# Last attention: normalised rows, their sum and the scale move to ScalarE; casts of the first mixture move to the beginning of a pair

### What is the reference?

```python
h = h + _L0_ffn_ref(_layernorm(h), ...)             # first mixture
h = h + _L1_attn_ref(_layernorm(h), Qw, Kw, Vw)     # last attention
h = h + _L1_ffn_ref(_layernorm(h), router_w, w1, w2)  # second mixture

def _layernorm(x, eps=1e-05):
    return (x - mean(x)) / sqrt(var(x) + eps)

def _L1_attn_ref(x, Qw, Kw, Vw):
    Q, K, V = x @ Qw, x @ Kw, x @ Vw
    scores = Q @ K.T / sqrt(256) + causal_mask
    return softmax(scores) @ V

def _L1_ffn_ref(x, ...):
    ...
    return combined + x      # x is the normalised row
```

### Which lines change?

In the last attention VectorE no longer writes `z` and `z3`: it makes a bias of one column (`less`, `less3` = -mean * rstd), and ScalarE computes the rows as rstd * h + bias. ScalarE also computes `base` = (1 + rstd) * h + bias, which was an addition on GpSimd. In ScalarE's body `z3` stands first, `base` between the copies of `qk` and `z3T`, and `z` last. The scale of the scores moves into the copy of `qk`, and the maximum is taken with its sign turned, so that the multiplication after it is gone. In the first mixture, VectorE casts the weights of the next pair before the products `hf` of this pair, each cast behind a wait for the hidden products `m0_h` of its expert; `target` is written later, and the wait for the store moves to it.

```diff
--- before.py
+++ after.py
@@ -1115,12 +1115,14 @@
             def mine_of(m, v, lap):
 
                 dve.wait_ge(S(f"m0_x{v}"), lap * 16 + 16)
-                dve.wait_ge(S(f"m0_stored{v}"), (lap + 1) * 16 * SC)
                 dve.scalar_tensor_tensor(mine[:, v], x[:, v, :, D:D + 2 * K0], order_f[:, bass.ds(m, 1)],
                                          x[:, v, :, D + 2 * K0:ROW], ALU.is_equal, ALU.mult).then_inc(S("m0_mine"), 1)
                 dve.wait_ge(S("m0_mine"), m + 1)
                 dve.tensor_reduce(found[:, v], mine[:, v].rearrange("p c (w n) -> p c w n", w=2), AX.X, ALU.add).then_inc(S("m0_found"), 1)
+
+            def places(m, v, lap):
                 dve.wait_ge(S("m0_found"), m + 1)
+                dve.wait_ge(S(f"m0_stored{v}"), (lap + 1) * 16 * SC)
                 dve.tensor_tensor(target[:, v], found[:, v, :, 1], k.spare[:], ALU.add).then_inc(S("m0_target"), 1)
             dve.wait_ge(S("m0_order_f"), 1)
             for v in range(2):
@@ -1129,6 +1131,10 @@
             with dve.Fori(0, count) as i:
                 for pair in range(TURN // 2):
                     both = [(i * TURN + v, v % 2, v) for v in (2 * pair, 2 * pair + 1)]
+
+                    for m, u, v in both:
+                        dve.wait_ge(S("m0_h"), m + 1)
+                        cast(u, (v + 2) % TURN, i * 2 + v // 2 + 1)
                     for m, u, v in both:
                         dve.wait_ge(S("m0_sg"), m + 1)
                         dve.tensor_tensor(hf[:, u], sg[:, u], bank[B_H + u][:, CAP0:2 * CAP0], ALU.mult).then_inc(S("m0_hf"), 1)
@@ -1136,9 +1142,9 @@
                         dve.wait_ge(S("m0_hh"), m + 1)
                         dve.tensor_tensor(hl[:, u], hf[:, u], hh[:, u].bitcast(F32), ALU.subtract).then_inc(S("m0_hl"), 1)
                     for m, u, v in both:
+                        places(m, v, i)
+                    for m, u, v in both:
                         lower(m + 2, u)
-                    for m, u, v in both:
-                        cast(u, (v + 2) % TURN, i * 2 + v // 2 + 1)
                     for m, u, v in both:
                         mine_of(m + 2, (v + 2) % TURN, i + (v + 2) // TURN)
 
@@ -1186,7 +1192,9 @@
         shares_of = k.shares[0:TOKENS * K0, :].rearrange("(q n) d -> q (n d)", n=K0)
         z, zT = sb("z", [P, 2, D], F32), sb("zT", [P, 2, KD, P], F32)
         qk, v = sb("qk", [P, 2, 2, KD, P], F32), sb("v", [P, 2, D], F32)
-        mx, shift = sb("mx", [P, 2], F32), sb("shift", [P, 2], F32)
+        shift = sb("shift", [P, 2], F32)
+
+        less, less3, more3 = (sb(n, [P, 2], F32) for n in ("less", "less3", "more3"))
         probs, total, recip = sb("probs", [P, 2, P], F32), sb("total", [P, 2], F32), sb("recip", [P, 2], F32)
         pT = sb("pT", [P, 2, P], F32)
         z3, z3T = sb("z3", [P, 2, D], F32), sb("z3T", [P, 2, KD, P], F32)
@@ -1205,7 +1213,7 @@
         B_ZT, B_QK, B_V, B_S, B_PT, B_O, B_Z3T, B_R = range(8)
         LOGITS, RANKS = slice(0, 2 * E1), slice(2 * E1, 4 * E1)
         DEPTH, FIRST, TURN = 6, 12, 4
-        scale = D ** -0.5
+        side_scale = D ** -0.25
         block = k.block
 
         def pair(t):
@@ -1306,7 +1314,14 @@
             act.preload_act_table(ACT.Exp)
 
             def body(at):
-                f, s, p, r, cc = at(1), at(2), at(3), at(4), pair(at(5))
+                a, f, s, p, r, cc = at(0), at(1), at(2), at(3), at(4), pair(at(5))
+                if r:
+                    r.made(act, S("la_less3"))
+                    r.before(act, S("la_z3T_turned"), 2)
+                    if r.const >= 2:
+                        act.wait_ge(S(f"la_stored{r.par}"), r.lap() * 16)
+                    act.activation(z3[:, r.par], k.h[:, r.t, :], ACT.Identity, bias=less3[:, r.par:r.par + 1],
+                                   scale=k.rstd[:, bass.ds(r.t, 1)]).then_inc(S("la_z3"), 1)
                 if p:
                     p.made(act, S("la_pT_turned"))
                     p.before(act, S("la_o"), 2)
@@ -1318,7 +1333,7 @@
                 if s:
                     s.made(act, S("la_shift"))
                     s.before(act, S("la_pT_turned"), 2)
-                    act.activation(probs[:, s.par], bank[B_S][:, 0:P], ACT.Exp, bias=shift[:, s.par:s.par + 1], scale=scale,
+                    act.activation(probs[:, s.par], bank[B_S][:, 0:P], ACT.Exp, bias=shift[:, s.par:s.par + 1],
                                    accum_out=total[:, s.par:s.par + 1]).then_inc(S("la_probs"), 1)
                 if cc:
                     cc.made(act, S("r1_centred"))
@@ -1327,8 +1342,13 @@
                 if f:
                     f.made(act, S("la_qk_projected"))
                     f.before(act, S("la_scores"), 2)
-                    act.copy(qk[:, f.par].rearrange("p n c q -> p (n c q)"), bank[B_QK][:]).then_inc(S("la_qk"), 1)
+                    act.activation(qk[:, f.par].rearrange("p n c q -> p (n c q)"), bank[B_QK][:], ACT.Copy, scale=side_scale
+                                   ).then_inc(S("la_qk"), 1)
                 if r:
+                    if r.const >= 2:
+                        act.wait_ge(S(f"la_out{r.par}"), r.lap() * 16)
+                    act.activation(base[:, r.par], k.h[:, r.t, :], ACT.Identity, bias=less3[:, r.par:r.par + 1],
+                                   scale=more3[:, r.par:r.par + 1]).then_inc(S("la_base"), 1)
                     r.made(act, S("la_z3T_turned"))
                     r.before(act, S("la_logits"), 2)
                     act.copy(z3T[:, r.par].rearrange("p c q -> p (c q)"), bank[B_Z3T][:, 0:D]).then_inc(S("la_z3T"), 1)
@@ -1336,6 +1356,11 @@
                     f.made(act, S("la_v_projected"))
                     f.before(act, S("la_o"), 2)
                     act.copy(v[:, f.par], bank[B_V][:, 0:D]).then_inc(S("la_v"), 1)
+                if a:
+                    a.made(act, S("la_less"))
+                    a.before(act, S("la_zT_turned"), 2)
+                    act.activation(z[:, a.par], k.h[:, a.t, :], ACT.Identity, bias=less[:, a.par:a.par + 1],
+                                   scale=k.rstd[:, bass.ds(a.t, 1)]).then_inc(S("la_z"), 1)
             steps(act, body, TILES, DEPTH, FIRST, TURN)
 
         @block.vector
@@ -1445,12 +1470,8 @@
 
             def scored(s):
                 s.made(dve, S("la_scores"))
-                s.before(dve, S("la_shift"), 2)
-                dve.tensor_reduce(mx[:, s.par:s.par + 1], bank[B_S][:, 0:P], AX.X, ALU.max).then_inc(S("la_max"), 1)
-                yield
-                s.made(dve, S("la_max"))
                 s.before(dve, S("la_probs"), 2)
-                dve.tensor_scalar(shift[:, s.par:s.par + 1], mx[:, s.par:s.par + 1], -scale, None, ALU.mult
+                dve.tensor_reduce(shift[:, s.par:s.par + 1], bank[B_S][:, 0:P], AX.X, ALU.max, negate=True
                                   ).then_inc(S("la_shift"), 1)
                 yield
 
@@ -1497,18 +1518,18 @@
                 if r:
                     r.made(dve, S("la_h_rstd"))
                     r.before(dve, S("la_base"), 2)
-                    if r.const >= 2:
-                        dve.wait_ge(S(f"la_stored{r.par}"), r.lap() * 16)
-                    dve.tensor_scalar(z3[:, r.par], k.h[:, r.t, :], k.mv[:, r.t, 0:1], k.rstd[:, bass.ds(r.t, 1)],
-                                      ALU.subtract, ALU.mult).then_inc(S("la_z3"), 1)
+                    dve.tensor_scalar(more3[:, r.par:r.par + 1], k.rstd[:, bass.ds(r.t, 1)], 1.0, None, ALU.add
+                                      )
+                    dve.tensor_scalar(less3[:, r.par:r.par + 1], k.mv[:, r.t, 0:1], k.rstd[:, bass.ds(r.t, 1)], -1.0,
+                                      ALU.mult, ALU.mult).then_inc(S("la_less3"), 1)
                 for chain in (adding, weighing, routing, adding, routing, weighing, routing, adding, routing, weighing, routing,
                               routing, weighing, routing, weighing):
                     next(chain, None)
                 if a:
                     a.made(dve, S("la_a_rstd"))
-                    a.before(dve, S("la_zT_turned"), 2)
-                    dve.tensor_scalar(z[:, a.par], k.h[:, a.t, :], k.mv[:, a.t, 0:1], k.rstd[:, bass.ds(a.t, 1)],
-                                      ALU.subtract, ALU.mult).then_inc(S("la_z"), 1)
+                    a.before(dve, S("la_z"), 2)
+                    dve.tensor_scalar(less[:, a.par:a.par + 1], k.mv[:, a.t, 0:1], k.rstd[:, bass.ds(a.t, 1)], -1.0,
+                                      ALU.mult, ALU.mult).then_inc(S("la_less"), 1)
                 for _ in routing:
                     pass
             steps(dve, body, TILES, DEPTH, FIRST, TURN)
@@ -1517,12 +1538,7 @@
         def _(pool):
             pool.wait_ge(S("m0_done"), 5)
             def body(at):
-                a, p, r, ww, w2 = at(0), at(3), at(4), pair(at(6)), pair(at(7))
-                if r:
-                    r.made(pool, S("la_z3"))
-                    if r.const >= 2:
```

(3 more changed lines are left out.)

### Where does the old version spend its time?

One profiled execution on the slowest core, in us unless ns is written; L12 is line 12 of the kernel. 1 busy time (PEld: TensorE's weight loads), 2 busy tenths in 40 slices (PEclk: granted clock), 3 DMA queues, 4 the chain that ended last, 5 costly groups with the idle time before them and its releaser, 6 DMA issues.

```text
span 710.0 us, 15776 instructions
## 1 busy us (share of the span) xinstructions
PE 586.0 (83%) x4993; PEld 511.3 (72%) x4993; DVE 482.2 (68%) x1556; ACT 370.3 (52%) x918; POOL 327.3 (46%) x340
## 2 busy tenths in 40 slices
PE   6789999999984577609988840899999999999993
PEld 5567777777753476508877720799999999999993
DVE  4854999999978768726889971466574846657461
ACT  4558888888861256603444320556282745628250
POOL 2210355554556336621376775425565456455504
PEclk9999999999975979958999955699999999999998
DMA  8997111000000356745457212143636345362502
GB/s 290 349 384 306 33 45 38 23 8 11 13 13 10 103 150 196 209 154 210 158 128 128 83 46 82 53 134 46 160 57 150 119 74 170 43 159 51 97 8 30
DMA packets 55879, 80.24 MB, mean 113 GB/s; under 512 B 14502, under 2 KB 44418, under 8 KB 53776
## 3 DMA queue, kind: packets, MB, share of 16 engines
q1 hardware_dynamic: 41744, 62.41, 28.4%
q0 software_dynamic: 14080, 17.15, 11.8%
HBM read 44.03 MB, written 42.32 MB: 122 GB/s over the span
## 4 chain that ended last, share of the span: by engine, by line
PE 56%; DVE 16%; issue 11%; DMA 6%; POOL 5%; ACT 4%; POOLq 1%; DVEq 1%; ACTq 0%; SPq 0%
PE psum L1657 17%; PE psum L1681 16%; DMA la_ac<-shares 3%; PE psum L449 2%; PE psum L542 2%; PE psum L468 2%; PE psum L1278 2%; PE psum L1696 2%; PE psum L1002 2%; POOL table L1539 1%; DMA shares<-m_yw,m_target 1%; PE psum L477 1%; PE psum L495 1%; DVE ha_q L785 1%; ACT ha_probs L571 1%
## 5 line engine op out<-in xcount | busy, mean ns | idle before, releaser
L1635 POOL DMA_INDIRECT out<-m_yw,m_slots x48 | 73.6, 1533 | 95.1 <-DVE m_yw L1791 83.1
L1681 PE MATMUL psum<-m_w2h,m_hh 128*128 128x256 f32 x320 | 92.4, 289 | 0.0
L820 POOL DMA_INDIRECT rows<-ha_row,ha_to x64 | 65.9, 1030 | 55.6 <-DVE ha_row L723 37.5
L1681 PE MATMUL psum<-m_w2h,m_hl 128*128 128x256 f32 x320 | 90.1, 281 | 0.0
L1681 PE MATMUL psum<-m_w2l,m_hh 128*128 128x256 f32 x320 | 89.8, 281 | 0.0
L1799 DVE TENSOR_TENSOR m_hl<-m_hf,m_hh 128x644 fp32r<-128x644 f32 x64 | 53.0, 828 | 40.7 <-ACT m_hh L1745 38.8
L1739 ACT ACTIVATE m_hf<-psum 128x644 f32<-128x644 f32 x64 | 45.1, 704 | 65.3 <-PE psum L1657 65.2
L571 ACT ACTIVATE ha_probs<-psum,ha_shift 128x128 f32<-128x128 f32 x256 | 73.6, 383 | 9.2 <-DVE ha_shift L648 9.0
L1624 POOL DMA_INDIRECT m_x<-z,m_slots x48 | 56.8, 1183 | 45.7 <-DMA m_slots<-table 33.2
L1681 PEld LDWEIGHTS psum<-m_w2h,m_hh 128*128 128x128 f32 x320 | 60.4, 189 | 1.5 <-DVE m_hl L1799 1.4
L1681 PEld LDWEIGHTS psum<-m_w2l,m_hh 128*128 128x128 f32 x320 | 60.3, 189 | 0.0
(11 more groups left out here) (271 smaller groups left out, 1558.7 us busy)
## 6 DMA issues: line engine op xcount, KB each, us to landing
raw<-in_w SPq DMA_DIRECT2D x16, 1024.0 KB, 5.0
rows<-zeros SPq DMA_DIRECT2D x4, 2176.0 KB, 19.0
shares<-zeros SPq DMA_DIRECT2D x4, 2048.0 KB, 17.1
la_ac<-shares SPq DMA_DIRECT2D x16, 512.0 KB, 4.8
m_x<-rows SPq DMA_DIRECT2D x20, 272.0 KB, 3.5
m_raw<-in_moe SPq DMA_DIRECT2D x20, 192.0 KB
z<-la_z SPq DMA_DIRECT2D x16, 128.0 KB, 3.5
out<-la_base SPq DMA_DIRECT2D x16, 128.0 KB
```

Source lines behind the costliest of these rows:

```text
L820: pool.indirect_dma_start(out=k.rows0, out_offset=bass.IndirectOffsetOnAxis(ap=to[:, t.quad, n:n + 1], axis=0), in_=row[:, t.quad], in_off ...
L1635: pool.indirect_dma_start(out=k.out, out_offset=bass.IndirectOffsetOnAxis(ap=slots[0:n, c_.par, c, 0:1], axis=0), in_=yw[0:n, c, :], in_of ...
L1681: mm = pe.matmul(bank[B_Y + c % 2][0:n, 0:D], part[:, f, c * P:c * P + n], w[:, f], start=f == 0 and j == 0, stop=f == FC1 - 1 and j == 2)
```

### How long did it take before?

| what | us |
|---|---|
| median of 3 runs | 709.43 (708.81 to 712.72) |
| the profiled execution's own time | 712.84 |
| its span | 710.0 |
| TensorE busy in the span | 586.0 (83%) |
| VectorE busy | 482.2 (68%) |
| ScalarE busy | 370.3 (52%) |
| GpSimd busy | 327.3 (46%) |
| hidden products of the first pair of experts begin, first mixture | 250.10 |
| those of the last pair begin | 295.25 |
| first projection of the last attention begins (line 1278, by the chain of waits) | 320.31 |
| the fifth begins | 340.99 |
| the last (sixteenth) begins | 404.07 |

### What was expected?

The prediction took a loop between VectorE and ScalarE to bound the last attention at about 7.2 to 7.4 us per step; 709.4 + 17 (loop) - 4 (mixture) gave about 722 us, between 708 and 734.

### Did it help?

The kernel now needs 4.5% more time.

The kernel after takes 742.31 us (median, 740.59 to 744.32) against 709.67 us of the kernel before in the same comparison: a ratio of 1.0453, with a 95% interval from 1.0412 to 1.0494. It is 32.6 us slower. The profiled execution has a span of 740.4 us against 710.0.

A forecast was written before the change was run, and what follows sets the result against it.

The forecast's parts named there:

- a loop between the engines: Last attention: z3 waits for less3 behind the maximum, and the projections wait behind z3; some 17 us over eleven steps.
- One reading of the forecast: Last attention, kernel before: the copies of pT and zT did not wait for VectorE's step; no size of its own.
- The length of the loop: Last attention, from one start of the projections to the next: about 7.2 to 7.4 us per step, against 5.7 before.
- the gain of the mixture: First mixture: casts no longer ahead of the hidden products; 0.3 to 0.6 us kept per pair, 2 to 4 over seven.
- The rival of the forecast: Last attention: ScalarE's wait for less3 is short against VectorE's load, all gains count, 692 us; chance of faster 0.16.
- VectorE's own relief: Last attention: VectorE loses z3, z and the product after the maximum, gains three one-column ops; 0.55 us less per tile.
- the forecast's hope that `base` on ScalarE would free those loads: Last attention: loads of shares queue behind base, and base on ScalarE would free them; VectorE waits 6.2 us in all.
- What moving the rows costs on ScalarE: Last attention: base ahead of the copy of z3T, and z3, each priced like a copy at 0.37 us.

### Why was the prediction right in its direction and wrong in its size?

The forecast was 722 us, slower, with 734 as its upper bound; measured were 742.31 us, so 32.6 us of loss where 12.6 were forecast. The loss comes from a loop between the engines, which the forecast had named; it had priced that loop at full clock alone and over too few steps, and had counted on a gain elsewhere that came only in part.

**The main cause was named rightly.** The forecast said that `z3`, put at the head of ScalarE's body, waits for a column that VectorE makes only behind the maximum of this step's scores, while the copies of `pT` and `zT`, and with them the projections, wait behind `z3` on the same engine; so scores, maximum, `z3`, copies and projections form a loop. That is the cause of the measured outcome. With `z3` moved behind those copies, and nothing else changed, the loss falls from 4.53% to 0.43%; with `z3` alone put at that head in the kernel before, 2.48% of loss appear. In one step of the kernel after, the copy of `pT` began at 427.60 us, behind `z3` on the same engine, though its input was done at 425.87. The Trainium skill, PSUM — Partial Sum Buffer, section Engine vs sequencer instructions, says that the queues of ScalarE, VectorE and GpSimd are strict first-in, first-out. By that rule the copy can't pass the block ahead of it, and the trace agrees.

One reading of the forecast was too strong: that before, the copies ahead of the projections did not wait for VectorE. From 341 to 404 us TensorE waited 4.1 us, at eight of the eleven transposes of `z`, for VectorE to write `z`, and the copy of `zT` waited for those transposes. But VectorE wrote that `z` at the end of its step before, so the copies did not stand behind the maximum of the same step as they do now.

**The length of the loop was right at full clock.** Forecast were 7.2 to 7.4 us a step; the steps at full clock took 7.27 to 7.44, but for the last (6.48). Term by term, in one step: from the projections to the end of the scores 4.59 us (forecast 4.22 + 0.37), from the maximum to `z3` 1.30 (1.02 + 0.3), from `z3` to the next projections 1.34 (0.37 + 0.37 + 0.5). The three add up to 7.23, and 0.04 us pass between scores and maximum. With ten transposes that nobody reads put into TensorE's gap of each step, the granted clock stayed at 1.00, and the eleven steps from the fifth to the last of the 16 projections took 80.34 us against 63.24 before the change (340.83 to 404.07 us): 17.1 us, where 17 were forecast.

**The step that failed first: the clock was taken as constant.** The forecast priced all steps by rows at full clock, without asking what the new gaps of TensorE would do to it. In the kernel after, TensorE waits 1.6 to 2.0 us for `pT` in each step but the last (1.0), and in six of the eleven steps the granted clock fell; these took 8.3 to 9.8 us. It cost 8.4 us: 88.73 us for the eleven steps, and 80.34 us with the gap filled. That alone carried the time past the forecast's upper bound: the kernel with the gap filled takes 1.0316 of the time before (734.01 us measured), which on the 709.67 us of the first comparison is an estimated 732.1 us, inside 734.

**The second: the loop was counted over too few steps.** It acts from the first tile that has a `z3`, so already between the third and the fifth projection. These two intervals went from 4.40 and 5.12 us to 6.18 and 7.75: 4.4 us that the sum did not have. With the gap filled they are 6.19 and 7.27, so about 0.5 of the 4.4 us goes with the clock as well.

**The third: the gain of the mixture, forecast at 2 to 4 us and taken as 4 in the sum, did not show in full.** In the traces of before and after its stretch is 0.8 us shorter. VectorE's casts did leave the place where TensorE waited some 1.08 us for them (7.2 us over the pairs), but they now delay the products behind them, and in three of the eight pairs they wait for weights; TensorE's waits ahead of the output products rose from 5.1 to 13.2 us. With the mixture's change alone the kernel is 3.7 us faster (0.9946), of which its stretch shows 1.7 us in the one trace. In the six traces, the time from the first hidden products to the first projection of the last attention is 68.1 to 69.5 us with this change (four traces) and 70.2 and 71.9 us without it (two). So a gain is there, and the forecast's 2 to 4 us are not refuted, but how much of it belongs to the mixture stays open.

Together: 17.1 us of the loop, 8.4 of the clock and 4.4 of the two earlier steps are 29.9 us, the growth between the third and the last projection. Of the other 0.5 us of the span, 1.21 us lie ahead of the first projection in the one execution that was traced: its hidden products began 2.12 us later than in the trace before, and 0.91 us of that was regained up to the first projection. That start lies anywhere from 250.10 to 252.34 us in the six traces; why was not tried.

**The rival of the forecast**, 692 us, asked that the wait for the column be short against VectorE's load. It was not: it ended 28.4 us of idle time of ScalarE. VectorE's own relief came as forecast, from 57.83 us of work in the stretch to 52.17, and the wait for shares fell from 6.2 to 3.1 us. Neither lay on the path any more. And without the loop they did not pay either: with `z3` moved behind the copies, VectorE's work in the stretch was 53.03 us, but it waited 10.6 us for shares, with `base` on ScalarE as in the kernel after, and the kernel was still 0.43% slower than before. That kernel has the mixture's change in it, which alone is worth 0.54%, so what is left of the attention's change costs about 1% even there. So the forecast's hope that `base` on ScalarE would free those loads is not borne out by that one trace; the fall to 3.1 us went along with longer steps.

**What moving the rows costs on ScalarE** was also mis-sized: 0.37 us was taken from a copy, and the three new operations take 0.59 to 0.61 us each, against 0.41 on VectorE. It changed the sum little, since neighbouring operations overlap in the trace: the copy of `z3T` starts 0.49 us behind the start of `base`. As that is still more than the 0.37 us forecast for `base`, the agreement of 4.59 us to the hundredth is luck. The Trainium skill, ScalarE: Activation LUTs, section What ACT_TABLE_LOAD costs, gives 280 ns plus 0.833 ns for each element with a bias from a column, and 93 ns for each further column operand. For 256 elements and two columns that is an estimate of 586 ns by that page, and the trace agrees with 589 to 610 ns.

### What carries over to other kernels?

When work moves to an engine that has time left, its place in that engine's program counts more than its duration: a block that waits for late data must stand behind everything that others wait for. Before it is placed, follow each wait ahead of a copy back through the engines; if the path returns to that copy, a step can't be shorter than its length, however idle the engines are. And price the step also for the lower clock, if the change opens a regular gap on TensorE.

### What did the runs show of the hardware that was not expected?

A gap of TensorE cost more than itself: with waits of 1.6 to 2.0 us for `pT` in nearly every step the granted clock was 0.87 over the stretch, and ten transposes, 1.25 us together, in each gap brought it to 1.00 and the kernel from 1.0453 to 1.0316 of the time before. With `z3` alone moved, TensorE had waits of the same size, in steps of about 6.8 us, and the clock of the stretch was 0.96, with two long steps of eleven; what decides between the two was not tried.

A load of shares that mostly lands within some 5 us (median 3.7 and 4.8 us from its issue in the kernels after and before, at most 6.0 and 8.0) took 10.79 us once, in the traced execution with `z3` moved behind the copies. With the loop gone this one load cost about 7.6 us, of which some 1.7 us are the lower clock of the projections behind the gap (3.62 us and not 1.95). Why it was late stays open.
